# Second stage of a fused attention kernel: the order of the work on four engines, and the engine of one copy

## The chip, the cores and the metric

The kernel is one program on one NeuronCore of a Trainium2 chip. The metric is its device time in microseconds (us). A core has several engines with queues of their own, each strictly in order: TensorE (PE in the profile, with its weight loads as PEld), VectorE (DVE), ScalarE (ACT), GpSimd (POOL), and SyncE (SP), which here only issues DMAs. They wait for each other through semaphores.

## The reference

```python
x = x + attention(layernorm(x))            # (8, 512, 128), 16 heads of 64, causal, full length
y = layernorm(x)
for l in range(6):                         # this loop is the second stage
    q, k, v = heads(shift_tokens(y) @ Wqkv[l])            # 128 -> 3 * 1024
    q = rotary(l2norm(q) * q_scale[l]); k = rotary(l2norm(k) * k_scale[l])
    p = softmax(mask(8.0 * q @ k_of_own_and_previous_window))  # windows of 32 tokens
    y = (p @ v) @ Wo[l] + y
    z = layernorm(shift_tokens(y)) * g[l] + b[l]
    a, gate = split(z @ W1[l] + b1[l])                    # 128 -> 2 * 341
    y = (a * gelu(gate)) @ W2[l] + b2[l] + y
out = x + y
```

## The kernel before

All data are fp32; the projections multiply high and low parts (three matmuls, helper `product`). The first stage is the causal attention; the change leaves it as it is. The second stage works through 48 **items**, one for each of the 6 layers and 8 batch rows. An item has 4 tiles of 128 tokens, and each tile two **units** of 8 heads, so an item has 8 units; the program calls the work of one unit's period a **slot** (`slot(n, i)`, i from 0 to 7; `unit(n, i + k)` is the unit k later).

A slot doesn't do all of one unit. It is a software pipeline written out by hand, the same on every engine, with each step on the unit that is due. For slot i of the version before:

- projection of queries and keys, `project_qk` (L395 to L397) for unit i+4, into PSUM banks pj0 (k=0, queries) and pj1 (k=1, keys); ScalarE squares them (`square`, L1231), VectorE multiplies by the rotary tables (`rotate`, L941 and L942) and sums the squares (`sum_squares`, L953); GpSimd adds the rotated halves (`add`, L1386)
- ScalarE takes the inverse norm of a tile (`inverse_norm`, L1241 and L1243, in even slots, after VectorE has clipped the sums, L957), and GpSimd multiplies by it (`normalise`, L1396)
- `turn_qk` (L693) transposes keys (k=1) and queries (k=0) of unit i+1 on TensorE into bank px; ScalarE copies the even keys (`copy_even_keys`, L1255) and the queries (`copy_queries`, L1265), VectorE the odd keys (`copy_odd_keys`, L991)
- `score` (L606 the mask, L610 the products) of unit i; VectorE's `row_max` (L963), ScalarE's eight `exponentials` (L1291), VectorE's `inverse_sum` (L971), GpSimd's `divide` (L1403); then `turn` (L621) transposes these probabilities into bank pt, and **`copy_turned`** (L979, VectorE) copies them to SBUF, as pT
- `project_v` of unit i+2, also into pj0 and pj1, is copied by ScalarE (`copy_v`, L1278) and spread by DMAs (L343); `weigh` (L639) of unit i-2 multiplies with pT (the value weights are already folded with Wo), and in odd slots `copy_y`, `turn_y` (L647) and `add_attention` (L1006) add a tile to y

The **feed-forward** of item n-1 is threaded through slots 1 to 7 of item n by `ffn_share(n, k)`: mean and variance by matmuls (L386, L390), `inverse_deviation` (L1134, L1136), three `ffn_gate` matmuls (L703) with ScalarE copies (L1301), one Gelu over 128x1536 between two loads of ScalarE's function table (L1305, L1306), three `ffn_up` (L710) with VectorE products (L1044), three `ffn_down` (L715) and `add_ffn` (L1049).

The order on an engine is exactly the order of the code; nothing schedules it. Item 0 has no feed-forward to carry, items 1 and later have. Two lines say where a score waits and where the probabilities are copied:

```python
pe.wait_ge(S["kq_out"], 2 * u + 2)              # score: both ScalarE copies of px done
dve.tensor_copy(pT[:, i % 2], pt[:]).then_inc(S["pt_out"], 1)   # copy_turned
```

## Time and profile before

| | |
|---|---|
| time, median of 3 runs (lowest to highest) | 4901.71 us (4876.02 to 4909.82) |
| the profiled execution: its own time, its span | 4879.75 us, 4878.1 us |
| PE, PEld busy in the span | 84%, 60% |
| DVE, ACT, POOL busy in the span | 70%, 65%, 48% |
| mean granted clock of PE | 0.962 |

The profile is one execution. A share of busy time is a mean over both stages, and the end of a PE matmul is modelled, so that PE's share isn't the share of its peak.

### The profile page before, as it was taken

Reading aid. Unit: us, or ns where it says so; the run is one execution under the profiler, and the core shown is the slowest. Engines: PE = TensorE matmul, PEld = TensorE weight load, DVE = VectorE, ACT = ScalarE, POOL = GpSimd, SP = SyncE. Lnnn points to the kernel's source line nnn. Section 1 sums busy time; section 2 is a strip of 40 time slices with the busy share of each in tenths; the row PEclk is TensorE's granted clock in tenths of the full one; section 3 lists DMA queues with packets and bytes.
Section 4 is the critical chain, followed back from the end, with each engine's and each line's share of the span. In section 5 each row is a group of like instructions: output and inputs, shape, how many; then the busy total and the mean of one; then the engine's idle time right before and its main releaser. Section 6 shows DMA issues by size and latency. Waiting matters only on the chain.

```text
span 4878.1 us, 137383 instructions
## 1 busy us (share of the span) xinstructions
PE 4088.5 (84%) x44560; PEld 2909.7 (60%) x44560; DVE 3399.7 (70%) x7019; ACT 3150.6 (65%) x10869; POOL 2360.0 (48%) x2203
## 2 busy tenths in 40 slices
PE   7888888878888888888888888888888888888887
PEld 5666666656656565555556555655655665556654
DVE  6666666667777677777777777777777777677764
ACT  4555555547666666767666666667666666667665
POOL 2000000026565656566656566565565566656653
PEclk9999999999999999999999999999999999999998
DMA  1111111112222322223222222222232222322222
GB/s 36 58 58 47 57 46 51 46 44 61 56 52 56 86 60 56 54 53 90 59 54 53 54 72 70 57 56 56 52 87 60 52 56 55 84 61 54 55 52 66
DMA packets 218120, 284.07 MB, mean 58 GB/s; under 512 B 70356, under 2 KB 88146, under 8 KB 217810
## 3 DMA queue, kind: packets, MB, share of 16 engines
q1 hardware_dynamic: 204754, 254.52, 20.9%
q0 software_dynamic: 13056, 25.17, 1.8%
q8 instruction: 224, 3.67, 0.3%
q14 instruction: 86, 0.70, 0.1%
HBM read 48.79 MB, written 29.36 MB: 16 GB/s over the span
## 4 chain that ended last, share of the span: by engine, by line
issue 39%; PE 27%; POOL 16%; ACT 10%; DVE 5%; DMA 1%; ACTq 0%; POOLq 0%; SPq 0%; DVEq 0%
POOL qkn L1396 7%; POOL qkn L1386 5%; PE ps L610 4%; PE po L639 4%; ACT pp L1291 4%; PE pj L395 3%; PE pj L397 2%; PE pj L396 2%; POOL pp L1403 2%; PE px L693 2%; DVE n L953 2%; ACT qv L1265 2%; PE ps L606 2%; PE po L715 2%; PE pt L621 2%
## 5 line engine op out<-in xcount | busy, mean ns | idle before, releaser
L1386 POOL TENSOR_TENSOR qkn<-qkn,rot 128x512 f32<-128x512 f32 x768 | 980.9, 1277 | 1505.1 <-DVE rot L942 1504.5
L1291 ACT ACTIVATE pp<-ps,nm 128x64 f32<-128x64 f32 x3072 | 930.8, 313 | 485.0 <-DVE nm L963 484.4
L395 PE MATMUL pj<-w_hl,x_lo 128*128 128x512 f32 x1600 | 844.9, 528 | 54.0 <-ACT qv L1278 41.7
L1396 POOL TENSOR_TENSOR qkn<-qkn,rn 128x512 f32<-128x512 f32 x768 | 801.0, 1043 | 2.8 <-ACT rn L1243 2.4
L1231 ACT ACTIVATE sq<-pj 128x512 f32<-128x512 f32 x768 | 465.7, 606 | 327.7 <-PE pj L397 219.8
L941 DVE TENSOR_TENSOR qkn<-pj,tab_c 128x512 f32<-128x512 f32 x768 | 526.8, 686 | 189.5 <-ACT sq L1231 159.3
L396 PE MATMUL pj<-w_hl,x_hi 128*128 128x512 f32 x1600 | 636.1, 398 | 0.0
L397 PE MATMUL pj<-w_hl,x_hi 128*128 128x512 f32 x1600 | 636.0, 398 | 0.0
L1291 ACT ACTIVATION_READ_ACCUMULATOR pp<-ps,nm 128x1 f32 x3072 | 632.4, 206 | 0.0
L1278 ACT ACTIVATE qv<-pj 128x512 f32<-128x512 f32 x768 | 455.4, 593 | 209.3 <-PE pj L397 207.9
L963 DVE TENSOR_REDUCE nm<-ps 128x8 f32<-128x512 f32 x384 | 265.6, 692 | 401.3 <-PE ps L610 401.2
L942 DVE TENSOR_TENSOR rot<-pj,tab_s 128x512 f32<-128x512 f32 x768 | 523.3, 681 | 0.0
L693 PE MATMUL px<-identf,qkn 128*128 128x128 f32 x3072 | 477.1, 278 | 32.9 <-POOL qkn L1396 26.6
L953 DVE TENSOR_REDUCE n<-sq 128x8 f32<-128x512 f32 x768 | 488.5, 678 | 1.5
L693 PEld LDWEIGHTS px<-identf,qkn 128*128 128x128 f32 x3072 | 360.2, 141 | 216.5 <-issue 128.5
L1160 ACT ACTIVATE pp<-ps,nm_a 128x128 f32<-128x128 f32 (+3 forms) x512 | 265.2, 523 | 334.5 <-DVE nm_a L841 334.5
L639 PE MATMUL po<-vw,pp 128*32 128x128 f32 x12288 | 444.2, 291 | 25.3 <-issue 24.5
L610 PE MATMUL ps<-k_bd,qv 128*32 128x128 f32 x12288 | 451.6, 294 | 0.0
L395 PEld LDWEIGHTS pj<-w_hl,x_lo 128*128 128x128 f32 x1600 | 305.1, 191 | 240.0 <-issue 132.8
L991 DVE COPY k_bd<-px 64x512 f32<-64x512 f32 x384 | 266.7, 695 | 221.0 <-PE px L693 220.5
L1403 POOL TENSOR_TENSOR pp<-pp,ri 128x512 f32<-128x512 f32 x384 | 402.8, 1049 | 16.7 <-DVE ri L971 16.7
L610 PEld LDWEIGHTS ps<-k_bd,qv 128*32 128x32 f32 x12288 | 378.2, 119 | 48.6 <-issue 10.7
(133 smaller groups left out, 7326.5 us busy)
## 6 DMA issues: line engine op xcount, KB each, us to landing
vw<-qv SPq DMA_DIRECT2D x3072, 64.0 KB, 2.0
wsplit<-w_hl SPq DMA_DIRECT2D x48, 512.0 KB, 3.1
w_hl<-wsplit POOLq DMA_DIRECT2D x48, 512.0 KB, 4.8
raw<-in_Wqkv SPq DMA_DIRECT2D x24, 256.0 KB, 2.8
sq<-in_Wqkv SPq DMA_DIRECT2D x6, 512.0 KB, 3.8
w_ffn<-in_Wo SPq DMA_DIRECT2D x6, 512.0 KB, 5.0
x_tok<-in_x SPq DMA_DIRECT2D x8, 256.0 KB, 4.9
x<-xin SPq DMA_DIRECT2D x8, 256.0 KB, 2.2
```

What stands on the lines that cost most here:

```text
L395: pe.matmul(bank, a_lo, b_hi, start=True, stop=False)
L396: pe.matmul(bank, a_hi, b_hi, start=False, stop=False)
L397: return pe.matmul(bank, a_hi, b_lo, start=False, stop=True)
L610: m = pe.matmul(bank[rows, j * P:(j + 1) * P], qT[:, t % 2, 4 * o + j, rows], window_keys(t, 4 * o + j, w), start=False, stop=True, skip_g ...
L639: m = pe.matmul(py[rows, 0:E], pT[:, i % 2, (2 * f + q) * P + w * WINDOW:(2 * f + q) * P + (w + 1) * WINDOW], vw[:, slot % TILES, blk, (2 ...
L693: m = pe.transpose(px[:, j * P:(j + 1) * P], qkn[:, t % 2, 2 * o + k, j * P:(j + 1) * P], identf[:])
L941: dve.tensor_tensor(qkn[:, t % 2, 2 * o + k].rearrange("p (h d) -> p h d", d=D), heads, tc, ALU.mult)
L942: dve.tensor_tensor(rot[:, k].rearrange("p (h s j) -> p h s j", s=2, j=D // 2), swapped, ts, ALU.mult).then_inc(S["rotated"], 1)
L953: dve.tensor_reduce(n2[:, t % 2, lo:lo + 8], sq[:, k].rearrange("p (h d) -> p h d", d=D), AX_X, ALU.add).then_inc(S["summed"], 1)
L1291: m = act.activation(v[:, h], ps[i % 2][:, h * D:(h + 1) * D].rearrange("p (f k) -> p f k", f=2), ACT.Exp, bias=nm[:, i % 2, h:h + 1], acc ...
L1386: pool.tensor_tensor(v, v, rot[:, k], ALU.add).then_inc(S["added"], 1)
L1396: pool.tensor_tensor(v, v, rn[:, t, lo:lo + 8].unsqueeze(2).to_broadcast([P, 8, D]), ALU.mult).then_inc((S["q_normed"], S["k_normed"])[k], 1)
```

## The change

On all four compute engines the second stage's slot is written in another order. **TensorE**: the keys' transposes come right behind the scores, the queries' transposes ahead of `turn` and of both query and key projections, `weigh` between the two value projections. **ScalarE**: the even keys' copy first, the queries' copy and the inverse norm ahead of both squares; it also gets `copy_turned`, an ACTIVATE with the function Copy between the last exponentials and the second square. **VectorE**: loses `copy_turned`; `inverse_sum` now follows one slot later, behind the first `rotate`, and the odd keys' copy goes ahead of `sum_squares`. **GpSimd**: `divide` first; `normalise` works on unit i+2 in place of i+1.

The feed-forward's steps get named places in the slot, and reach from slot 1 of the next item to slot 2 of the one after (numbered 8, 9, 10). The eleven matmuls stand one by one: mean in slot 2 ahead of the queries' transposes, variance and gate 0 in 3, gates 1 and 2 in 4, up 0 and 1 in 5, up 2 in 6, and down 0, 1 and 2 in slots 7, 8 and 9. ScalarE has `inverse_deviation` in slot 3 behind the first two exponentials, gate copies in 3, 4 and 4, the Gelu with its two table loads at the end of slot 4; VectorE has `ffn_scale` in 3 and the products in 5, 5 and 6 and `add_ffn` in 10, behind `rotate`. The mean waits for that `add_ffn`. Item 1 is written out ahead of the loops, and three slots are added at the end.

```diff
+            def ffn_down(n, i):
+                if i == 0:
+                    pe.wait_ge(S["prod"], n * HCH + HCH)
+                m = pe.matmul(pf[:], w2[0:HROWS[i], i], hidden[0:HROWS[i], i], start=(i == 0), stop=(i == HCH - 1))
+                if i == HCH - 1:
+                    m.then_inc(S["w2_mm"], 1)
...
+                if at == (2, "values"):
                     pe.wait_ge(S["ln_lead"], n + 1)
                     pe.wait_ge(S["ln_lag"], n + 1)
+                    if past(n):
+                        pe.wait_ge(S["y2"], n)
                     mean(pf, n + 2 * BATCH)
...
+                elif at == (7, "keys"):
+                    ffn_down(n, 0)
+                elif at == (8, "weigh"):
+                    ffn_down(n, 1)
+                elif at == (9, "score"):
+                    ffn_down(n, 2)
...
                 after, ahead, beyond = unit(n, i + 1), unit(n, i + 2), unit(n, i + 4)
+                def ffn(place):
+                    ffn_share(n - 2, i + UNITS, place)
+                    ffn_share(n - 1, i, place)
                 if held(here[0]):
                     score(*here)
+                ffn("score")
+                if held(after[0]):
+                    turn_qk(*after, 1)
+                ffn("keys")
+                if held(ahead[0]):
+                    project_v(*ahead, 0)
                 if held(earlier[0]):
                     weigh(*earlier)
-                if held(ahead[0]):
-                    project_v(*ahead, 0)
-                if held(after[0]):
-                    turn_qk(*after, 1)
+                ffn("weigh")
                 if held(ahead[0]):
                     project_v(*ahead, 1)
+                ffn("values")
+                if held(after[0]):
+                    turn_qk(*after, 0)
+                ffn("queries")
                 if held(last[0]):
                     turn(*last)
                 if held(earlier[0]) and i % 2 == 1:
                     turn_y(earlier[0], earlier[1] // 2)
-                if held(n - 1):
-                    ffn_share(n - 1, (i, 0))
                 if held(beyond[0]):
                     project_qk(*beyond, 0)
-                if held(after[0]):
-                    turn_qk(*after, 0)
+                ffn("project")
                 if held(beyond[0]):
                     project_qk(*beyond, 1)
-                if held(n - 1):
-                    ffn_share(n - 1, (i, 1))
...
             def slot(n, i):
                 here, last, earlier = unit(n, i), unit(n, i - 1), unit(n, i - 2)
                 after, passed, beyond = unit(n, i + 1), unit(n, i + 3), unit(n, i + 4)
+                def ffn(place):
+                    ffn_share(n - 2, i + UNITS, place)
+                    ffn_share(n - 1, i, place)
                 if held(here[0]):
                     row_max(*here)
                 if held(passed[0]):
                     rotate(*passed, 1)
+                ffn("rotary")
+                if held(last[0]):
+                    inverse_sum(*last)
+                if held(after[0]):
+                    copy_odd_keys(*after)
+                ffn("keys")
+                if held(passed[0]):
+                    sum_squares(*passed, 0)
+                ffn("early")
                 if held(earlier[0]) and i % 2 == 1:
                     copy_y(earlier[0], earlier[1] // 2)
-                if held(after[0]):
-                    copy_odd_keys(*after)
-                if held(last[0]):
-                    copy_turned(*last)
+                if held(passed[0]):
+                    sum_squares(*passed, 1)
+                ffn("sums")
+                if i in (3, 7) and held(n + 1):
+                    split_for_qkv(n + 1, i // 4)
                 if held(earlier[0]) and i % 2 == 1:
                     add_attention(earlier[0], earlier[1] // 2)
-                if held(n - 1):
-                    ffn_share(n - 1, (i, 0))
-                if held(passed[0]):
-                    sum_squares(*passed, 0)
-                    sum_squares(*passed, 1)
-                if i in (3, 7) and held(n + 1):
-                    split_for_qkv(n + 1, i // 4)
-                if held(n - 1):
-                    ffn_share(n - 1, (i, 1))
+                ffn("late")
                 if held(beyond[0]):
                     rotate(*beyond, 0)
-                if held(here[0]):
-                    inverse_sum(*here)
...
+            def copy_turned(n, i):
+                u = n * UNITS + i
+                act.wait_ge(S["pturned"], u + 1)
+                if past(u - 1):
+                    act.wait_ge(S["pv"], u - 1)
+                act.activation(pT[:, i % 2], pt[:], ACT.Copy).then_inc(S["pt_out"], 1)
...
             def slot(n, i):
-                here, after, ahead, beyond = unit(n, i), unit(n, i + 1), unit(n, i + 2), unit(n, i + 4)
-                if held(n - 1) and i in (3, 4):
-                    ffn_share(n - 1, (i, 0))
+                here, last, after, ahead, beyond = unit(n, i), unit(n, i - 1), unit(n, i + 1), unit(n, i + 2), unit(n, i + 4)
+                if held(after[0]):
+                    copy_even_keys(*after)
                 if held(here[0]):
                     exponentials(*here, 0, 2)
+                ffn_share(n - 1, i, "early")
+                if held(here[0]):
+                    exponentials(*here, 2, 4)
                 if held(ahead[0]):
                     copy_v(*ahead, 0)
                 if held(here[0]):
-                    exponentials(*here, 2, 4)
-                if held(after[0]):
-                    copy_even_keys(*after)
+                    exponentials(*here, 4, 6)
                 if held(ahead[0]):
                     copy_v(*ahead, 1)
-                if held(here[0]):
-                    exponentials(*here, 4, 6)
-                if held(n - 1) and i not in (3, 4):
-                    ffn_share(n - 1, (i, 0))
-                if held(n - 1):
-                    ffn_share(n - 1, (i, 1))
+                if held(after[0]):
+                    copy_queries(*after)
+                if i % 2 == 0 and held(ahead[0]):
+                    inverse_norm(ahead[0], ahead[1] // 2)
                 if held(beyond[0]):
                     square(*beyond, 0)
+                ffn_share(n - 1, i, "queries")
                 if held(here[0]):
                     exponentials(*here, 6, 8)
-                if held(after[0]):
-                    copy_queries(*after)
+                if held(last[0]):
+                    copy_turned(*last)
+                ffn_share(n - 1, i, "late")
                 if held(beyond[0]):
                     square(*beyond, 1)
-                if i % 2 == 0 and held(ahead[0]):
-                    inverse_norm(ahead[0], ahead[1] // 2)
-                if held(n - 1):
-                    ffn_share(n - 1, (i, 2))
+                ffn_share(n - 1, i, "end")
...
             def slot(n, i, layer=None):
-                last, after, passed, beyond = unit(n, i - 1), unit(n, i + 1), unit(n, i + 3), unit(n, i + 4)
-                if held(after[0]):
-                    normalise(*after, 1)
+                last, ahead, passed, beyond = unit(n, i - 1), unit(n, i + 2), unit(n, i + 3), unit(n, i + 4)
                 if held(last[0]):
                     divide(*last)
-                if held(after[0]):
-                    normalise(*after, 0)
+                if i in (2, 6) and held(n + 1):
+                    shift_for_qkv(n + 1, i // 4)
                 if held(passed[0]):
                     add(*passed, 1)
-                if i in (2, 6) and held(n + 1):
-                    shift_for_qkv(n + 1, i // 4)
+                if held(ahead[0]):
+                    normalise(*ahead, 1)
                 if i == 1 and held(n - 1):
                     shift_for_ffn(n - 1)
+                if held(ahead[0]):
+                    normalise(*ahead, 0)
                 if held(beyond[0]):
                     add(*beyond, 0)
```

**How instructions move, TensorE.** The end of slot 6 of item 0, from `turn` (L621) or the queries' transposes (L693) to the next slot's scores (L606), before:

```order
L621 MATMUL pt<-identf,pp 128x128 x4
L395 MATMUL pj<-w_hl,x_lo 128x512
L396 MATMUL pj<-w_hl,x_hi 128x512
L397 MATMUL pj<-w_hl,x_hi 128x512
L693 MATMUL px<-identf,qkn 128x128 x4
L395 MATMUL pj<-w_hl,x_lo 128x512
L396 MATMUL pj<-w_hl,x_hi 128x512
L397 MATMUL pj<-w_hl,x_hi 128x512
L606 MATMUL ps<-band,identb 32x512 x4
```

and with the change:

```order
L693 MATMUL px<-identf,qkn 128x128 x4
L621 MATMUL pt<-identf,pp 128x128 x4
L395 MATMUL pj<-w_hl,x_lo 128x512
L396 MATMUL pj<-w_hl,x_hi 128x512
L397 MATMUL pj<-w_hl,x_hi 128x512
L395 MATMUL pj<-w_hl,x_lo 128x512
L396 MATMUL pj<-w_hl,x_hi 128x512
L397 MATMUL pj<-w_hl,x_hi 128x512
L606 MATMUL ps<-band,identb 32x512 x4
```

Behind the queries' transposes stood one projection (L395 to L397) ahead of the next scores, and now `turn` and two projections stand there.

**ScalarE.** Slot 1 of item 1, from the copy of the second half of the values (qv<-pj) to the second square (sq<-pj), before:

```order
L1278 ACTIVATE qv<-pj 128x512
L1291 ACTIVATE pp,rs<-ps,nm 128x2x32 x2
L1228 ISA
L1230 REGISTER_ALU
L1231 ACTIVATE sq<-pj 128x512
L1291 ACTIVATE pp,rs<-ps,nm 128x2x32 x2
L1262 REGISTER_ALU
L1265 ACTIVATE qv<-px 128x512
L1228 REGISTER_ALU
L1231 ACTIVATE sq<-pj 128x512
```

and with the change, where L1301 is the values' copy, L1288 the queries' copy, L1254 a square, L1323 two exponentials and L1310 the turned probabilities' copy:

```order
L1301 ACTIVATE qv<-pj 128x512
L1285 REGISTER_ALU
L1288 ACTIVATE qv<-px 128x512
L1251 ISA
L1253 REGISTER_ALU
L1254 ACTIVATE sq<-pj 128x512
L1323 ACTIVATE pp,rs<-ps,nm 128x2x32 x2
L1310 ACTIVATE pp<-pt 128x512
L1251 REGISTER_ALU
L1254 ACTIVATE sq<-pj 128x512
```

The queries' copy (qv<-px) moved ahead of the first square and the exponentials, and the copy from pt is new.

**VectorE.** Slot 4 of item 0, from the row maximum to the end of the slot, before:

```order
L963 TENSOR_REDUCE nm<-ps 128x8
L941 TENSOR_TENSOR qkn<-pj,tab_c 128x512
L942 TENSOR_TENSOR rot<-pj,tab_s 128x512
L991 COPY k_bd<-px 64x4x128
L979 COPY pp<-pt 128x512
L953 TENSOR_REDUCE n<-sq 128x8 x2
L957 TENSOR_SCALAR n<-n 128x32
L941 TENSOR_TENSOR qkn<-pj,tab_c 128x512
L942 TENSOR_TENSOR rot<-pj,tab_s 128x512
L971 RECIPROCAL ri<-rs 128x8
```

and with the change, where L983 is the row maximum, L961 and L962 are `rotate`, L1003 the odd keys, L973 and L977 the sums of squares:

```order
L983 TENSOR_REDUCE nm<-ps 128x8
L961 TENSOR_TENSOR qkn<-pj,tab_c 128x512
L962 TENSOR_TENSOR rot<-pj,tab_s 128x512
L991 RECIPROCAL ri<-rs 128x8
L1003 COPY k_bd<-px 64x4x128
L973 TENSOR_REDUCE n<-sq 128x8 x2
L977 TENSOR_SCALAR n<-n 128x32
L961 TENSOR_TENSOR qkn<-pj,tab_c 128x512
L962 TENSOR_TENSOR rot<-pj,tab_s 128x512
```

The copy from pt is gone from ahead of the sums of squares, and the reciprocal (L971, above as the slot's last row) now stands behind the first `rotate` of the next slot.

## Rows read from the trace of the kernel before

**Rows 1.** Waits from 2000 to 4000 us: who waited for whom, us, times, longest.

```profile
PE ps L606 <- ACT qv L1265: 146.1, 151, 2.2
```

**Rows 2.** All row maxima (durations, first and last start), and the first of item 1.

```profile
L963 DVE TENSOR_REDUCE nm<-ps x384: 691/692/693, 1085.7 to 4825.1; 128x8 f32<-128x512 f32 x192
...
1149.72 0.69 DVE L963 TENSOR_REDUCE nm<-ps 128x8 f32<-128x512 f32 x1
```

**Rows 3.** Windows, an item without feed-forward, one with: PE, PEld, DVE, ACT, POOL, clock, DMA.

```profile
1093.29:1158.31 65.02, 52.39 (x719) 40.76 (x723) 50.75 (x97) 46.75 (x184) 45.03 (x43) 1.00 0.27 65
1171.48:1249.63 78.15, 66.81 (x763) 47.17 (x762) 56.70 (x106) 53.58 (x194) 47.48 (x45) 0.96 0.23 55
```

**Rows 4.** Timeline of slot 5 of item 0: start, us, engine, line, tiles, idle before.

```profile
1124.30 0.40 PE L606 MATMUL ps<-band,identb 128*32 128x512 bf16 x4 [1.31 <-ACT qv L1265]
...
1124.42 0.19 DVE L971 RECIPROCAL ri<-rs 128x8 f32<-128x8 f32 x1
...
1125.40 1.05 PE L639 MATMUL po<-vw,pp 128*32 128x128 f32 x32
1125.65 0.69 DVE L963 TENSOR_REDUCE nm<-ps 128x8 f32<-128x512 f32 x1 [1.04 <-PE ps L610]
...
1126.38 0.51 PE L395 MATMUL pj<-w_hl,x_lo 128*128 128x512 f32 x1
...
1126.83 1.05 POOL L1403 TENSOR_TENSOR pp<-pp,ri 128x512 f32<-128x512 f32 x1
1126.86 0.68 DVE L942 TENSOR_TENSOR rot<-pj,tab_s 128x512 f32<-128x512 f32 x1
...
1127.19 0.60 PE L693 MATMUL px<-identf,qkn 128*128 128x128 f32 x4
...
1127.60 0.50 PE L395 MATMUL pj<-w_hl,x_lo 128*128 128x512 f32 x1
...
1128.40 0.60 PE L621 MATMUL pt<-identf,pp 128*128 128x128 f32 x4
1128.46 0.58 ACT L1255 ACTIVATE k_bd<-px 64x512 f32<-64x512 f32 x1
...
1128.86 0.48 PE L395 MATMUL pj<-w_hl,x_lo 128*128 128x512 f32 x1
...
1129.03 0.69 DVE L979 COPY pp<-pt 128x512 f32<-128x512 f32 x1 [0.51 <-PE pt L621]
...
1129.65 0.60 PE L693 MATMUL px<-identf,qkn 128*128 128x128 f32 x4
...
1129.84 1.27 DVE L953 TENSOR_REDUCE n<-sq 128x8 f32<-128x512 f32 x2
...
1130.00 0.48 PE L395 MATMUL pj<-w_hl,x_lo 128*128 128x512 f32 x1
...
1130.61 0.60 ACT L1231 ACTIVATE sq<-pj 128x512 f32<-128x512 f32 x1 [0.50 <-DVE n L953]
...
1131.68 0.60 ACT L1265 ACTIVATE qv<-px 128x512 f32<-128x512 f32 x1
...
1132.34 0.40 PE L606 MATMUL ps<-band,identb 128*32 128x512 bf16 x4 [1.39 <-ACT qv L1265]
```

**Rows 5.** PE timeline at the three `ffn_down` matmuls, item with feed-forward.

```profile
2554.84 2.74 PE L715 MATMUL po<-hidden,w_ffn 128*128 128x512 f32 x6
2557.02 0.80 PE L395 MATMUL pj<-w_hl,x_lo 128*128 128x512 f32 x1
```

**Rows 6.** ACT timeline around a Gelu.

```profile
2531.37 1.28 ACT L1305 ACT_TABLE_LOAD   x1
2532.67 1.49 ACT L1305 ACTIVATE hidden<-hidden 128x1536 f32<-128x1536 f32 x1
2534.17 1.28 ACT L1306 ACT_TABLE_LOAD   x1
2535.47 0.31 ACT L1291 ACTIVATE pp<-ps,nm 128x64 f32<-128x64 f32 x1
```

78 lines of the change are left out of this document (40 added, 38 removed).

## Prediction, made before the changed kernel had run

> **What bounds the kernel now.** I read the second stage first, since the change leaves the first alone. The row maximum occurs once a slot, so its starts clock the stage: 384 of them from 1085.7 to 4825.1 us [rows 2]. Item 1 starts at 1149.72, so item 0, which carries no feed-forward, took 64.0 us (8.0 a slot), and the 375 slots from there to the last took 3675.4 us, 9.80 a slot or 78.4 us an item. The two windows [rows 3] show that no engine is full: without feed-forward, 65.0 us hold 50.8 of DVE, 46.8 of ACT and 45.0 of POOL; with it, 78.2 us hold 56.7, 53.6 and 47.5. So the bound is a loop of waits, and the list of waits names its end: the first matmul of the scores waits for ScalarE's copy of the queries, 151 times in 2000 us, 146.1 us in total [rows 1].
>
> One slot shows the loop [rows 4]. PE starts `score` at 1124.30 and issues its last projection at 1130.00. With starts as marks PE needs 1.10 for the scores, 0.98 `weigh`, 0.81 a value projection, 0.41 the keys' transposes, 0.80 the second value projection, 0.46 `turn` with `turn_y`, 0.79 a query projection, 0.35 the queries' transposes, and about 0.80 for the last: 6.50 us. The next scores start at 1132.34, 8.04 after the first, behind 1.39 of idle time charged to the queries' copy. That copy (1131.68) is late because it stands behind the first square, whose row says that it waited 0.50 us for the sums of squares (1129.84), and these stood behind `copy_turned` (1129.03), itself waiting 0.51 us for `turn`. So: PE turns, DVE copies, DVE sums, ACT squares, ACT exponentials, ACT copies the queries, PE scores.
>
> **The change, part by part.** I lay out a slot of the changed order from these rows, zero being the start of `score`.
>
> *The cut loop.* The scores take 1.10 and the keys' transposes follow; they are ready 0.60 later, at about 1.7. Values, `weigh`, values: 1.10 + 0.41 + 0.81 + 0.98 + 0.80 = 4.10. There the queries' transposes need the even keys copied (1.7 + 0.58 = 2.3, as ACT now does them first) and the odd ones (below). They are ready at 4.10 + 0.60 = 4.7, and ScalarE copies them before any square. The next scores come only after `turn` and two projections, 6.5 or later. The 1.39 us wait ends.
>
> *What is late next.* VectorE's chain: row maximum at 1.35 (1125.65 - 1124.30), second rotary product 1.21 later and 0.68 long, so 3.24; the second value projection wants it at 3.3. The reciprocal of the last unit, now here, is 0.19, then `divide` on POOL 1.05, and `turn` can start at 4.5, with handoffs 4.6; PE gets there at 4.10 + 0.35 = 4.45. Then 0.46 and two projections of 0.8: 6.65. The odd keys are done at about 3.4 + 0.69 = 4.1. All four marks lie within 0.2 us of PE's own time, so I take 6.7 us a slot in place of 6.50: 8 x 6.7 = 53.6 an item against 64.0. Bounds: 6.5 if nothing waits (52.0) and 7.2 if each of these handoffs costs 0.15 more (57.6).
>
> *The copy on ScalarE.* No row shows this copy there; the nearest are the queries' copy, the same shape from PSUM, 0.60, and VectorE's own, 0.69 [rows 4]. I take 0.60, 0 to 0.69 as bounds, since starts of such instructions can overlap the end of the one before. ACT's load becomes 46.75 / 8 + 0.60 = 6.44 a slot. It starts at 1.7 and would be done at 8.2, before the next slot's keys at 6.7 + 1.7 = 8.4. So the copy is hidden by 0.2 us, in slots with nothing else. Without that cover it costs 8 x 0.6 = 4.8 an item. Behind it in the queue stand the second square and the next even keys; for the square wait VectorE's `rotate` at 1.35 + 0.61 of the next slot, 8.66 against 8.2. VectorE loses 0.69 a slot: nothing by itself, but the sums no longer wait for `turn`.
>
> *Norms two units ahead.* In even slots ScalarE waits for the clipped sums: odd keys 4.1, sums 1.27, clip 0.2, so 5.6, and its own arrival is at about 5.6 too (8.2 less the square, two exponentials, copy and square behind it, some 0.65 each). The first query projection to be squared ends at 5.9 anyway, so I count nothing. POOL then has both `normalise` done a slot ahead of need: nothing. POOL's own load is 45.0 / 8 = 5.6 of 6.7.
>
> *The feed-forward on PE.* Three matmuls were busy for 2.74, and the next began 2.18 after the first [rows 5]: 0.73 to 0.91 each, I take 0.85. Eleven are 9.4 us (8.0 to 10.0). They are work for PE, the fullest engine, so all of it counts, in place of the 78.4 - 64.0 = 14.4 that it costs now; waits for the norm, the gate copies and the products go where each partner now has half a slot. Each moved wait looks met: the mean's new wait for `add_ffn` has it done at about 4.0 against 4.10; down 2 is issued a slot before that. `turn_y` in slot 3 comes 0.5 late behind `ffn_scale`.
>
> *The Gelu.* Load, Gelu, load run from 2531.37 to 2535.47, 4.10 us [rows 6]. Slot 4 is 6.7 + 1.7 long on PE, 8.4. ACT does 1.7 + 6.44 + two gate copies 1.2 + 4.10 = 13.4, and should begin slot 5 at 8.4 + 1.7 = 10.1: 3.3 late. The even keys then are ready at 1.7 + 3.3 + 0.6 = 5.6 in slot 5, and PE wants them at 4.10 + 0.85 = 4.95. That costs 0.7, and the projections behind the late value copies 0.4 more: 1.1 us. Bounds: 0 and the full 3.3.
>
> The Trainium skill has a price against this: "ScalarE: Activation LUTs", section "What ACT_TABLE_LOAD costs", gives a drain of 1.38 us besides the 1.28 of each switch. Here the Gelu starts 0.02 us behind its load's end, and the next exponential 0.02 behind the second [rows 6], so the trace doesn't agree.
>
> *Sum.* 53.6 + 9.4 + 1.1 + 0.6 (`turn_y` and small change) = 64.7 us an item against 78.4: 13.7 x 46.9 items = 643. Item 0: 64.0 - 53.6 = 10. The tail behind the last row maximum, 4878.1 - 4825.1 = 53 us, is one feed-forward's chain and final DMAs; the added slots hold nothing else: 0. The granted clock, 0.96 in an item with feed-forward against 1.00 in one without [rows 3], should come near 1.00, since long idle stretches go; I counted at full clock already. So 4879.75 - 653 = 4227 on the profiled execution. The median of the three runs lies 22 us above that execution; I add about half: **4240 us**. From the bounds, with not all at one end at once: an item of 62.2 (16.2 x 46.9 + 12 = 772 less, 4108, so 4120) to 68.5 (9.9 x 46.9 + 6 = 470 less, 4410).
>
> **Rivals.** *1. ScalarE becomes the bound.* For: it is late after the Gelu and has 0.2 us to spare elsewhere; in-order queues lose more than a layout on paper shows: now it idles 18.3 of 65.0 us. Against: most of that idling hangs on the loop that is cut. If 1.0 us of idling a slot stays, a slot is 7.44, 59.5 an item; with 9.4 of feed-forward and the 4.1 of the Gelu not hidden, 73.0. Then 5.4 x 46.9 + 4 = 257 less: about 4630, and this family reaches from 4410 to 4700.
>
> *2. The table switch has a hidden drain.* This is a mechanism of this kernel if something other than the gaps in rows 6 is held up, and there are two switches a Gelu. By the rows alone the bound is the uncovered block, 3.3 in place of 1.1: 2.2 x 46.9 = 103 more, 4340. It lies in the range. (By the figure of the Trainium skill's "ScalarE: Activation LUTs", section "What ACT_TABLE_LOAD costs", two drains would be an estimated 2.8 us an item, 129 us in all; the trace doesn't agree so far.)
>
> *3. Slower: the norm's wait.* Place: ScalarE, even slots. `inverse_norm` stood last in the slot; now squares, two exponentials and `copy_turned` queue behind it, for them `rotate`, and for that PE's banks. It decides the time when the clipped sums come later than laid out. To lose 1% (49 us, 1.0 an item) an item must last 79.4, 14.7 above 64.7, so each of four even slots 3.7 more: sums clipped at 9.3 in place of 5.6. At 4.5 late it would be 18.0 an item: 82.7, 4.3 x 46.9 = 202 slower, 5080. For: VectorE's queue ahead of it holds five steps. Against: none of them waits for ScalarE's work in the same slot.
>
> *4. The order isn't what binds,* and the loop closes at the old length through something not seen (a DMA of the values, say): within 1%, 4880 to 4930. The listed order shows that the steps did move.
>
> **How the numbers follow.** The forecast with its own range, 4120 to 4410, gets 0.73, rival 2 inside it 0.04, rival 1 0.16, slower 0.04, no change 0.03. To leave no more than 2 in 10 out the range goes a little into rival 1: **4110 to 4520**. Measurements of this kernel tell about 1%. Faster by more than that 0.93, within it 0.03, slower 0.04.
>
> **What would show it.** Row maxima 6.6 to 6.9 us apart in slots without feed-forward, and an item of about 65; the scores' wait for the queries' copy almost gone; slot 5 to 6 about 9.5 us, the longest; a granted clock of 0.98 or more; 384 ScalarE copies from pt of 0.60; PE 90% busy or more. Wrong would be ScalarE with next to no idle time and PE waiting for its copies in ordinary slots (rival 1), or waits of ScalarE for the clipped sums over 1 us (rival 3).

## The result, and the profile after

The changed kernel took 4688.16 us (median of 4, 4658.02 to 4702.34) against 4894.78 us (median of 4) for the kernel before: a ratio of 0.957, interval 0.951 to 0.963. It is faster, as forecast, but by 207 us and not by 655, and the time lies outside the range of 4110 to 4520. The profiled execution of the changed kernel took 4658.02 us, its fastest.

The page of the changed kernel, its engines, its instruction queue (packets, MB), the end of the chain and three groups (busy, mean ns | idle before):

```profile
PE 4112.5 (88%) x44560; PEld 2879.3 (62%) x44560; DVE 3365.9 (72%) x6635; ACT 3335.4 (72%) x11253; POOL 2414.3 (52%) x2203
q8 instruction: 411, 6.73, 0.6%
PE 56%; issue 26%; DVE 7%; ACT 6%; POOL 4%; DVEq 1%; DMA 1%; SPq 0%; ACTq 0%; POOLq 0%
L1430 POOL TENSOR_TENSOR qkn<-qkn,rn 128x512 f32<-128x512 f32 x768 | 816.3, 1081 | 270.8 <-ACT rn L1266 270.8
L1323 ACT ACTIVATE pp<-ps,nm 128x64 f32<-128x64 f32 x3072 | 919.0, 309 | 17.4 <-DVE nm L983 16.3
```

Its row maxima, which answer to [rows 2]; and, in the group view of 1500 to 4500 us, ScalarE's new copy:

```profile
L983 DVE TENSOR_REDUCE nm<-ps x384: 679/681/694, 1087.3 to 4599.7; 128x8 f32<-128x512 f32 x192
```

```profile
L1310 ACT ACTIVATE pp<-pt 128x512 f32<-128x512 f32 x323 | 195.6, 606 | 0.0
```

The same 384 maxima now span 3512.4 us in place of 3739.4. Items 1 to 46 last 73.9 us on average (from the start of item 1's first row maximum, 1146.8, to that of item 47, 4545.0), against 78.4 before and 64.7 forecast. Item 0, without feed-forward, takes 59.5 us, 7.44 a slot, where 6.6 to 6.9 was the sign given. The list of waits has another head. Waits of PE from 2000 to 4000 us (in total, times, longest), to be read against [rows 1]:

```profile
PEld ps L606 <- issue: 134.2, 215, 3.7
...
PE po L647 <- DVE y_tok L1012: 61.1, 27, 4.2
PE ps L606 <- issue: 54.3, 21, 3.3
...
PE ps L610 <- issue: 44.9, 21, 2.7
...
PE px L693 <- ACT k_bd L1278: 21.0, 27, 0.8
```

The wait for the queries' copy is gone altogether. In its place stand `turn_y`'s wait for the copied output, once an item, and "issue" at the scores: time in which PE waited for nothing that another engine does. ("Issue" has 26% of the chain at the end of the page too, but it had 39% before, so that share by itself points at nothing.)

**Where it goes inside an item.** Not all items are alike. Item 20 is one of those that follow the layout best. PE's timeline, the starts of its scores:

```profile
2546.36 0.40 PE L606 MATMUL ps<-band,identb 128*32 128x512 bf16 x4
...
2554.96 0.40 PE L606 MATMUL ps<-band,identb 128*32 128x512 bf16 x4
...
2562.65 0.40 PE L606 MATMUL ps<-band,identb 128*32 128x512 bf16 x4
...
2570.22 0.40 PE L606 MATMUL ps<-band,identb 128*32 128x512 bf16 x4
...
2581.72 0.40 PE L606 MATMUL ps<-band,identb 128*32 128x512 bf16 x4
...
2590.11 0.40 PE L606 MATMUL ps<-band,identb 128*32 128x512 bf16 x4
...
2599.88 0.40 PE L606 MATMUL ps<-band,identb 128*32 128x512 bf16 x4
...
2607.40 0.40 PE L606 MATMUL ps<-band,identb 128*32 128x512 bf16 x4
...
2615.03 0.40 PE L606 MATMUL ps<-band,identb 128*32 128x512 bf16 x4
```

The differences are the slots, beside the layout of the prediction (6.70, plus 0.85 for each feed-forward matmul, plus 0.5 in slot 3 and 1.1 in slot 5):

| slot | 0 | 1 | 2 | 3 | 4 | 5 | 6 | 7 | item |
|---|---|---|---|---|---|---|---|---|---|
| laid out | 7.55 | 7.55 | 7.55 | 8.90 | 8.40 | 9.50 | 7.55 | 7.55 | 64.6 |
| item 20 | 8.60 | 7.69 | 7.57 | 11.50 | 8.39 | 9.77 | 7.52 | 7.63 | 68.7 |

Six slots are right within 0.3 us. The excess is 1.05 in slot 0 and 2.6 in slot 3. PE's timeline has one long wait in each, for the rotary product and for the copied output:

```profile
2549.04 0.51 PE L395 MATMUL pj<-w_hl,x_lo 128*128 128x512 f32 x1 [0.82 <-DVE rot L962]
...
2579.19 0.33 PE L647 MATMUL po<-identf,y_tok 128*128 128x128 f32 x1 [1.93 <-DVE y_tok L1012]
```

Of 46 such items only a few are this short: between most, PE stands still. The jump back from item 11 to item 12, on PE's timeline:

```profile
1948.95 0.40 PE L397 MATMUL pj<-w_hl,x_hi 128*128 128x512 f32 x1
1951.95 0.40 PE L606 MATMUL ps<-band,identb 128*32 128x512 bf16 x4 [2.61 <-issue]
1952.17 0.62 PE L610 MATMUL ps<-k_bd,qv 128*32 128x128 f32 x16
1954.72 1.08 PE L610 MATMUL ps<-k_bd,qv 128*32 128x128 f32 x16 [1.93 <-issue]
...
1958.06 1.93 PE L639 MATMUL po<-vw,pp 128*32 128x128 f32 x32
```

PE idles 2.61 and 1.93 us, for no one, within the first 6 us of the loop's body; then `weigh` takes 1.93 where it took 1.08 a slot before. Windows ahead of the gaps and behind them (PE, PEld, DVE, ACT, POOL, clock, DMA):

```profile
1940.00:1949.00 9.00, 9.00 (x104) 6.64 (x102) 7.08 (x14) 7.42 (x28) 7.39 (x8) 1.00 0.32 76
...
1955.00:1960.00 5.00, 5.00 (x56) 3.40 (x48) 4.05 (x8) 2.82 (x14) 2.07 (x2) 0.52 0.01 3
```

The granted clock is 1.00 (2.4 GHz) up to the gaps and 0.52, near its lower level of 1.2 GHz, for some 5 us behind them. Between item 20 and 21 nothing of the kind stands. PE's loop makes 45 passes (items 2 to 46) and so 44 jumps back. In the row maxima, 34 of the 44 look like the first case: slot 7 takes 11.9 to 14.2 us where it takes 8.6 without, and slot 0 behind it 8.7 to 10.0 instead of 7.7. Each of these 34 jumps goes with nine packets of 16 KB on the queue "instruction"; the other ten go with none. So three causes were open: PE's loop, the 2.6 in slot 3 and the 1.05 in slot 0.

### The profile page after: what moved, and what is told of

Its sections match the earlier page's. It is cut to its first block, busy times and chain, and to the rows that moved or that the text cites. A ratio compares the mean times of both kernels' runs of the same rounds, so it can differ in the third digit from the quotient of the medians.

```text
span 4656.3 us, 137192 instructions
## 1 busy us (share of the span) xinstructions
PE 4112.5 (88%) x44560; PEld 2879.3 (62%) x44560; DVE 3365.9 (72%) x6635; ACT 3335.4 (72%) x11253; POOL 2414.3 (52%) x2203
## 4 chain that ended last, share of the span: by engine, by line
PE 56%; issue 26%; DVE 7%; ACT 6%; POOL 4%; DVEq 1%; DMA 1%; SPq 0%; ACTq 0%; POOLq 0%
PE pj L395 8%; PE px L693 7%; PE pj L397 6%; PE po L639 6%; PE pj L396 6%; PE ps L610 6%; PE po L715 3%; PE pt L621 3%; PE po L703 3%; PE ps L606 2%; DVE rot L962 2%; PE po L710 2%; DVE xn L1047 1%; ACT hidden L1337 1%; ACT L1338 1%
## 5 line engine op out<-in xcount | busy, mean ns | idle before, releaser
L1430 POOL TENSOR_TENSOR qkn<-qkn,rn 128x512 f32<-128x512 f32 x768 | 816.3, 1081 | 270.8 <-ACT rn L1266 270.8
L1323 ACT ACTIVATE pp<-ps,nm 128x64 f32<-128x64 f32 x3072 | 919.0, 309 | 17.4 <-DVE nm L983 16.3
L395 PE MATMUL pj<-w_hl,x_lo 128*128 128x512 f32 x1600 | 887.6, 555 | 30.9 <-DVE rot L962 19.1
L961 DVE TENSOR_TENSOR qkn<-pj,tab_c 128x512 f32<-128x512 f32 x768 | 526.9, 686 | 447.5 <-ACT sq L1254 442.3
L397 PE MATMUL pj<-w_hl,x_hi 128*128 128x512 f32 x1600 | 645.4, 403 | 0.0
L396 PE MATMUL pj<-w_hl,x_hi 128*128 128x512 f32 x1600 | 642.1, 401 | 0.0
L1323 ACT ACTIVATION_READ_ACCUMULATOR pp<-ps,nm 128x1 f32 x3072 | 630.8, 205 | 0.0
L1254 ACT ACTIVATE sq<-pj 128x512 f32<-128x512 f32 x768 | 464.6, 605 | 201.3 <-PE pj L397 191.3
L1301 ACT ACTIVATE qv<-pj 128x512 f32<-128x512 f32 x768 | 459.2, 598 | 132.8 <-PE pj L397 129.5
L693 PE MATMUL px<-identf,qkn 128*128 128x128 f32 x3072 | 498.2, 286 | 51.8 <-ACT k_bd L1278 34.9
L962 DVE TENSOR_TENSOR rot<-pj,tab_s 128x512 f32<-128x512 f32 x768 | 522.9, 681 | 0.0
L973 DVE TENSOR_REDUCE n<-sq 128x8 f32<-128x512 f32 x768 | 506.3, 680 | 10.4
L693 PEld LDWEIGHTS px<-identf,qkn 128*128 128x128 f32 x3072 | 362.0, 144 | 240.4 <-issue 141.3
L610 PE MATMUL ps<-k_bd,qv 128*32 128x128 f32 x12288 | 427.2, 280 | 71.6 <-issue 71.6
L395 PEld LDWEIGHTS pj<-w_hl,x_lo 128*128 128x128 f32 x1600 | 312.3, 195 | 242.3 <-issue 175.1
L1278 ACT ACTIVATE k_bd<-px 64x512 f32<-64x512 f32 x384 | 226.9, 591 | 325.0 <-PE px L693 320.8
L610 PEld LDWEIGHTS ps<-k_bd,qv 128*32 128x32 f32 x12288 | 357.6, 112 | 113.8 <-issue 79.5
L639 PEld LDWEIGHTS po<-vw,pp 128*32 128x32 f32 x12288 | 329.2, 114 | 154.7 <-issue 149.9
```

The costliest lines, as they stand in the source:

```text
L395: pe.matmul(bank, a_lo, b_hi, start=True, stop=False)
L396: pe.matmul(bank, a_hi, b_hi, start=False, stop=False)
L397: return pe.matmul(bank, a_hi, b_lo, start=False, stop=True)
L610: m = pe.matmul(bank[rows, j * P:(j + 1) * P], qT[:, t % 2, 4 * o + j, rows], window_keys(t, 4 * o + j, w), start=False, stop=True, skip_g ...
L639: m = pe.matmul(py[rows, 0:E], pT[:, i % 2, (2 * f + q) * P + w * WINDOW:(2 * f + q) * P + (w + 1) * WINDOW], vw[:, slot % TILES, blk, (2 ...
L693: m = pe.transpose(px[:, j * P:(j + 1) * P], qkn[:, t % 2, 2 * o + k, j * P:(j + 1) * P], identf[:])
```

## Experiments

All times are medians, all ratios against the kernel before on the same chip, with 95% interval. "Straight" means that PE's loop over the items is written out; the other engines keep their loops.

**1. PE's loop written out.** In the changed kernel, in the kernel before, and half of it (two items a pass):

```diff
-            with pe.Fori(2, LAST) as n:
+            for n in range(2, LAST):
                 item(n)
```
```diff
-            with pe.Fori(2, LAST) as n:
-                item(n)
+            item(2)
+            with pe.Fori(0, (LAST - 3) // 2) as j:
+                item(2 * j + 3)
+                item(2 * j + 4)
```

> The changed kernel with TensorE's second-stage loop written out (items 2 to 46 as straight code; the other engines keep their loops, and the work and its order are the same). Theory A (what the traces suggest): the jump back at the end of TensorE's loop body costs an item some 6 us whenever the instructions must be fetched anew, which 34 of 45 items of the changed kernel show (8.6 becomes 12.9, 7.7 becomes 9.6), so straight code gives 34 x 5.9 = 200 us back: a ratio to before of about 0.915, 4480 us, and no slot 7 over 9 us except at a layer's end. Rival B: the gap at the loop's end is something else, another engine's branch or the DMAs of the values, and it stays: ratio 0.957, as the changed kernel. Rival C: straight code fetches all its instructions all the time and the fetches disturb others: slower than the changed kernel, over 0.96.

> The kernel before with TensorE's second-stage loop written out in the same way. Theory A: before, TensorE waited for the queries' copy at a slot's start anyway, and only 15 of 46 items show fetches, with some 2 us (7.9 becomes 9.6 to 11.6, of which 1.4 comes back in the next slots); so 15 x 2 = 30 us: ratio 0.993. If so, the change lost about 170 us of its gain to the loop. Rival B: no effect, 1.00. Rival C: slower, over 1.01.

> The changed kernel with two items in each pass of TensorE's loop, so 22 jumps back in place of 45. Theory A, with a price for each jump: if each of the 22 now has to fetch (the body is twice as long), 22 x 5.9 = 130 us against 200: ratio 0.943, 4615 us. A variant of A, in which a body that is short enough is sometimes kept and a longer one never: all 22 jumps show the gap and all items show fetches. Rival B: 0.957 with gaps at every item's end.

Measured: the changed kernel straight 4465.79 us, **0.914** [0.910, 0.918]; the kernel before straight 4828.81, **0.988** [0.985, 0.992]; pairs 4610.45, **0.943** [0.940, 0.947]. Straight, most items of the changed kernel take 68.7 us; each fetches six or seven blocks of 16 KB, and slot 7 is 8.6 every time. In pairs every jump back has its gap (slot 7 of 13.5 to 14.7 us) and the boundary in the middle of the body has none (8.6). So it is the jump that costs, not the fetching: 222 us in the changed kernel, 66 in the one before (62 against the looped executions on the same chip). The like comparison of the two orders is then 4465.79 against 4828.81: the change is worth 363 us, of which the loop hid 156.

**2. What decides whether a jump fetches.** A body that leaves out three quarters of `weigh`'s matmuls (24 a slot, 192 an item, and as many weight loads; the expectation's 96 is wrong by that factor, its blocks are right), and the changed kernel once more.

```diff
-                for q in range(2):
-                    for f in range(2):
+                for q in range(1):
+                    for f in range(1, 2):
```

> Kernel: the changed kernel as it is (looped on PE) with three quarters of the weighing matmuls left out, so that PE's loop body holds some 96 fewer matmuls with their weight loads (about 1.5 instruction fetches of 16 KB less of the 6 to 7 that straight code needs an item). Theory A (whether a jump back stalls depends on how the body's length lies to the blocks that are held): the number of instruction fetches falls from 411 to under 300 and the gap behind slot 7 (12.3 to 14.2 us instead of 8.6) is gone in most items. Theory B (every body over some held part is fetched anew): 7 or more fetches at nearly every jump, and the gap of 4 to 6 us stays in most items. The leaving out itself makes an item up to 8 x 0.75 = 6 us shorter, so the time alone says little: 4300 to 4450 by B, 4100 to 4250 by A.

> Kernel: the changed kernel itself, unchanged, once more. PE's program is the same word for word in it and in the version with ffn_scale late, yet 34 of 45 jumps back fetched the body anew in the one and 44 in the other. Theory A (whether a jump fetches depends on the moment of the jump, not on where the body lies): the count differs again from 34, anywhere from 20 to 45, and the time follows it, about 4460 + 5.8 us a fetching jump: 4576 to 4721. Theory B (it is fixed by the program, and the other version's VectorE code moved something): again 34, at 4650 to 4665.

The page's line of the short body:

```profile
q8 instruction: 99, 1.62, 0.2%
```

Measured: 4416.57 us (one execution); items 4 to 46 show no fetch at all, and slot 7 is 8.5 or 8.6 in all of them: A, by the fetches and the gaps. By its time it is not: 4416.57 lies in B's range and over A's, because an item didn't get 6 us shorter. It takes 68.5 us, against 68.7 with all of `weigh` and straight code: what PE no longer does it now waits, 2.5 us for the copied output in slot 3 (1.9 with all of it) and 1.7 for the even keys in slot 5 (0.8). So PE's own work isn't the only bound of the new order.

The changed kernel again: 4729.69 us (9 over A's range), 501 packets, and all 44 jumps fetch nine blocks, where the same program had 34. Its time is 71.7 us longer; 6.3 of that lie ahead of the first row maximum, and 65 for 10 jumps more are 6.5 each. So the count isn't fixed by the program: B is out. This fits the spread: the changed kernel's executions lie 44 us apart, and straight 10. That the changed body is only just too long to be held is argued from the shorter body alone, and what tips a jump is not settled. Before the change 14 of 45 jumps fetched.

The Trainium skill has this in "Runtime: NRT & Kernel Launch", section "Instruction fetch mechanics": code is fetched in sequence in blocks of 16 KB, and a branch to a target that is no longer held waits for its fetch. The traces agree, with packets of 16 KB and about 6 us a jump: the profiled execution is 195.7 us over the straight one, 5.8 for each of its 34 jumps, and the second one 267.4, 6.1 for each of 44. The page gives no price.

**3. Slot 3: `ffn_scale` later on VectorE.** Looped as the changed kernel, then straight.

```diff
-                elif at == (3, "early"):
+                elif at == (3, "sums"):
                     ffn_scale(n)
```

> The changed kernel with VectorE's ffn_scale in slot 3 behind copy_y and the second sum of squares (place sums) in place of ahead of them (place early). Theory: in slot 3 TensorE waits 2.3 us for the copied y tile, since copy_y stands behind the scaling, which itself waits for the inverse deviation; moved, that wait goes and the gate matmul waits less than 1 us, so slot 3 falls from 10.5 to about 9: 46 x 1.5 = 70 us less, ratio 0.943. Rival: the gate matmul takes the wait over in full, slot 3 stays at 10.5 and the ratio at 0.957.

> TensorE written out as in the first experiment, and ffn_scale behind copy_y as in the fourth. In the fourth's trace slot 3 fell from 10.5 to 9.8 and slot 4 from 8.4 to 8.1, but more of its jumps fetched than in the changed kernel. Without jumps the full 1.0 to 1.6 us an item should show: 46 to 70 us less than 4466, ratio 0.903. Rival: the two don't add up, since in the first experiment slot 3 has no wait that a jump could hide; then 0.914.

Measured: looped 4655.44, **0.952** [0.949, 0.956]; straight 4396.65, **0.899** [0.897, 0.901], with items of 67.7 us. The looped version missed its expectation because all 44 of its jumps fetched (501 packets); the slots changed alike in both. Slot 3 fell from 11.50 to 10.51: `turn_y` had waited 1.93 us for `copy_y`, which stood behind `ffn_scale`. In the kernel before, `ffn_scale` stood behind `copy_y` too, so it was the change that brought this wait: 69 us by the two straight versions. What was left of slot 3, on PE's timeline of the straight version:

```profile
2471.37 0.66 PE L693 MATMUL px<-identf,qkn 128*128 128x128 f32 x4 [0.21 <-POOL qkn L1430]
2472.33 1.13 PE L390 MATMUL po<-hidden,mean_w 128*128 128x512 f32 x2 [0.30 <-ACT hidden L1152]
...
2478.67 1.10 PE L703 MATMUL po<-xn,w_ffn 128*128 128x512 f32 x2 [0.94 <-DVE xn L1049]
```

The keys' transposes wait for the norm 0.21, the variance for its square 0.30, the first gate matmul for the scaled norm 0.94: 1.45 of the 1.6 over the layout.

**4. VectorE's steps beside GpSimd's `normalise`.** The group view of VectorE from 1500 to 4500 us (mean ns behind the comma), before:

```profile
L1016 DVE TENSOR_TENSOR x_lo<-yT,x_hi 64x256 fp32r<-64x256 f32 x76 | 31.7, 417 | 10.8
...
L1035 DVE TENSOR_TENSOR xn<-xn,hidden 128x512 f32<-128x512 f32 x38 | 26.3, 692 | 1.2
L1014 DVE TENSOR_SCALAR x_hi<-yT 64x256 fp32r x76 | 22.1, 291 | 2.4
```

and the same steps in the changed kernel:

```profile
L1047 DVE TENSOR_TENSOR xn<-xn,hidden 128x512 f32<-128x512 f32 x40 | 75.2, 1880 | 0.0
...
L1028 DVE TENSOR_TENSOR x_lo<-yT,x_hi 64x256 fp32r<-64x256 f32 x80 | 58.2, 727 | 11.4
L1026 DVE TENSOR_SCALAR x_hi<-yT 64x256 fp32r x80 | 57.0, 712 | 2.5
```

These three lines of `ffn_scale` and `split_for_qkv` are the same instructions, and on average 1.7 to 2.7 times as long. The 2.7, of the multiply L1047, is the mean of two kinds: 1.56 us in ordinary items and up to 4.16 in the five at a layer's end. Of the other two lines, `ffn_scale`'s second step went from 546 to 883, and the split's last (L1029) stayed at 423. The multiply ran beside GpSimd's addition of the rotated halves, the other long ones beside its `normalise`. The experiment leaves out seven eighths of the normalise multiplication in slots 3 and 7 (straight, scale late); the next one puts the split behind the rotary products.

```diff
-                v = qkn[:, t % 2, 2 * o + k].rearrange("p (h d) -> p h d", d=D)
+                heads = 1 if i in (1, 5) else 8
+                v = qkn[:, t % 2, 2 * o + k].rearrange("p (h d) -> p h d", d=D)[:, 0:heads]
```
```diff
-                if i in (3, 7) and held(n + 1):
-                    split_for_qkv(n + 1, i // 4)
                 ...
                 if held(beyond[0]):
                     rotate(*beyond, 0)
+                if i in (3, 7) and held(n + 1):
+                    split_for_qkv(n + 1, i // 4)
```

> Kernel: the straight-code version with ffn_scale late (ratio 0.899, items of 67.7 us), in which GpSimd's normalise multiplies only one head of eight (64 of 512 columns) in slots 3 and 7; the rest of that multiplication is left out. Theory A (VectorE's steps are long there because the normalise runs beside them): the split's first half comes back from 0.71 to 0.29 us, its second from 0.74 to 0.42, the clip and the square-sum steps to their own lengths, and slots 3 and 7 get 0.5 to 1.2 us shorter each: 1 to 2.4 us an item, 47 to 110 us, ratio 0.877 to 0.889. Theory B (the lengths come from something else, a DMA or VectorE itself): durations and slot lengths stay, ratio 0.897 to 0.901. Theory C: durations come back but the slots stay, since PE's own work or ScalarE sets them: 0.895 to 0.90.

> Kernel: the same version (0.899, 67.7 us) with VectorE's split of the next item's input (slots 3 and 7) put behind the rotary products that PE's projections wait for, instead of ahead of them. Theory A (in slot 7 PE's second query projection waits for the rotary product, which stands behind the lengthened split: 0.82 us of wait there before): slots 3 and 7 get 0.5 to 0.9 us shorter each, 1.0 to 1.8 us an item, 47 to 85 us, ratio 0.882 to 0.890. Theory B (slot lengths there are PE's own work): no change, 0.897 to 0.901. Against it: the split then meets the next slot's row maximum and could delay that by up to 1 us.

One line of each version's split (ns minimum/median/maximum), first with the whole normalise, then with one head:

```profile
L1026 DVE TENSOR_SCALAR x_hi<-yT x96: 291/1073/1142, 1072.9 to 4288.4; 64x256 fp32r x90, 64x256 fp32r<-64x256 f32 x6
```

```profile
L1026 DVE TENSOR_SCALAR x_hi<-yT x96: 291/334/386, 1072.9 to 4200.0; 64x256 fp32r x90, 64x256 fp32r<-64x256 f32 x6
```

Measured: one head 4311.99, **0.880** [0.876, 0.883]; items of 66.3. The split's durations come back, slot 0 falls from 8.60 to 7.56 (the layout's 7.55) and slot 3 from 10.51 to 10.13: A. What is removed is GpSimd's own time as well, but PE's 0.82 us wait for the rotary product in slot 0 was the only one there, and that product stood behind the split. The multiply of `ffn_scale` had come back already by its later place (681 at the median in both versions). Item 0, without feed-forward, falls from 59.5 us in the changed kernel to 55.4.

The split last gave 4427.73, **0.903** [0.900, 0.907]: 31 us worse, a miss. VectorE at the end of its slot 7 there:

```profile
2454.22 0.68 DVE L962 TENSOR_TENSOR rot<-pj,tab_s 128x512 f32<-128x512 f32 x1
2454.93 0.29 DVE L1026 TENSOR_SCALAR x_hi<-yT 64x256 fp32r x1
2455.36 1.29 DVE L1028 TENSOR_TENSOR x_lo<-yT,x_hi 64x256 fp32r<-64x256 f32 x1
2456.67 0.42 DVE L1029 TENSOR_TENSOR x_lo<-yT,x_hi 64x256 fp32r<-64x256 f32 x1
2457.12 0.69 DVE L983 TENSOR_REDUCE nm<-ps 128x8 f32<-128x512 f32 x1
```

The wait went from the rotary product to the next row maximum, behind a split that is as long there (1.29), as the expectation's last sentence feared.

**5. Each part of the change undone, or done alone.** All straight. The norms one half tile ahead again (GpSimd's old slot order); the queries' copy on ScalarE behind the first square and the last exponentials again; `copy_turned` on VectorE again, behind its late steps; and, in the kernel before, `copy_turned` alone moved to ScalarE (the reverse of the third edit below, without the change's order).

```diff
+                if held(after[0]):
+                    normalise(*after, 1)
                 if held(last[0]):
                     divide(*last)
+                if held(after[0]):
+                    normalise(*after, 0)
                 ...
-                if held(ahead[0]):
-                    normalise(*ahead, 1)
-                if held(ahead[0]):
-                    normalise(*ahead, 0)
```
```diff
-                if held(after[0]):
-                    copy_queries(*after)
                 ...
                     exponentials(*here, 6, 8)
+                if held(after[0]):
+                    copy_queries(*after)
```
```diff
-                act.activation(pT[:, i % 2], pt[:], ACT.Copy).then_inc(S["pt_out"], 1)
+                dve.tensor_copy(pT[:, i % 2], pt[:]).then_inc(S["pt_out"], 1)
```

> Kernel: the straight-code version of the changed kernel (first experiment, ratio 0.914, items of 68.7 us) with GpSimd's slot order alone put back: the normalise steps work one half tile ahead again and in their old places. Theory A (the norms two ahead cover a wait): PE's transposes of the next keys now wait for GpSimd's normalise, which would have to follow ScalarE's norm within the slot; 0.5 to 1.5 us a slot more in the slots behind which the norm is new (every second), so 2 to 6 us an item, 100 to 280 us, ratio 0.935 to 0.97. Theory B (what GpSimd's order costs is contention with VectorE, and the cover is worth nothing): the normalise moves away from VectorE's feed-forward steps in slots 3 and 7, and the item comes to 67 to 68.5, ratio 0.90 to 0.914.

> TensorE written out, the changed order, but on ScalarE the queries' copy back behind the first square and the last exponentials (ahead of copy_turned), as it was before the change. Theory A: this copy's place is what cut the loop; it would end at about 7.7 us after the start of the scores in place of 5.3, where TensorE wants it at 6.7: 1.0 us a slot, 8 an item, 375 us more than 4466: ratio 0.99. Rival B: TensorE's new order alone (two projections and turn behind the queries' transposes) gives enough cover: below 0.93.

> TensorE written out, the changed order kept, but copy_turned back on VectorE, placed late in the slot (ahead of rotate on query data). It tells what the engine of this copy is worth. Theory A: the order is what counts and the copy is hidden on either engine: 0.914, within 0.004. Rival B: ScalarE is close to its limit (it works 78% of the time, and the Gelu makes it late), so the 0.6 us off its slot shorten slot 5 by up to 1 us and others a little: 46 to 100 us less, ratio 0.895 to 0.905. Rival C: VectorE is the tighter one, since rotate in turn holds TensorE's banks: 0.5 us a slot in odd slots, 90 us more, 0.93.

> The kernel before with TensorE written out, and only copy_turned moved to ScalarE, behind the queries' copy and ahead of the second square. Before, the sums of squares stood behind this copy on VectorE, and the first square and the queries' copy behind the sums. Theory A: with the copy gone from there the sums start at most 1.2 us earlier, the queries' copy some 0.5 to 1.0 earlier, and each slot gets about 0.5 to 0.8 us shorter: 46 x 5 = 230 us off 4829, ratio 0.94. Rival B: the order of ScalarE alone holds the queries' copy (the last exponentials stand ahead of it), and the added 0.6 eats the rest: ratio 0.985 to 0.99, as without the move. Rival C: the late copy delays weigh: over 1.0.

| kernel | us | ratio | beside |
|---|---|---|---|
| norms late | 5308.50 | 1.084 [1.079, 1.088] | +843 over 4465.79 |
| queries' copy late | 4761.02 | 0.974 [0.972, 0.976] | +295 over 4465.79 |
| `copy_turned` on VectorE | 4489.23 | 0.918 [0.916, 0.920] | +23 over 4465.79 |
| before, `copy_turned` on ScalarE | 4724.02 | 0.966 [0.964, 0.968] | -105 from 4828.81 |

Waits from 2000 to 4000 us with the norms late, then with the queries' copy late:

```profile
PEld px L693 <- POOL qkn L1430: 527.1, 183, 4.6
...
PE px L693 <- POOL qkn L1430: 465.2, 183, 4.3
```

```profile
PEld ps L606 <- ACT qv L1288: 324.8, 211, 2.2
...
PE ps L606 <- ACT qv L1288: 233.4, 211, 1.8
```

The norm's lead is the largest cover in the new order: PE asks for the keys straight behind the scores, and with the norm one half tile ahead it waits 2.5 us each time (465.2 / 183), and 843 / 47 = 18 us an item are lost. Both theories had bounded that too low. The edit is GpSimd's whole old order, with `divide` behind a `normalise` again; PE shows no other wait than this one in these 2000 us. The same trace has VectorE's steps back at their old lengths (multiply 693 ns, split 292 and 418), with VectorE's own new order kept: it takes GpSimd's new order to stretch them. The queries' copy late brings back the very wait of [rows 1], larger (233.4 in place of 146.1); its forecast was 0.99. `copy_turned` alone gave about what A and B had between them. In the changed order the copy isn't quite free on ScalarE: on VectorE slot 5, behind the Gelu, is 9.29 in place of 9.77, but slot 0 is 9.21 in place of 8.62. (The 23 us are small: the two intervals touch, though no execution of the one is as fast as any of the other.) The parts don't add up: 843, 295 and 23 are prices with everything else in place, and the whole is 363.

**6. The feed-forward, and the best version.** The last part, undone for the three down matmuls; the first gate matmul behind slot 3's last projection; both together. All straight with the scale late.

```diff
-                elif at == (7, "keys"):
-                    ffn_down(n, 0)
-                elif at == (8, "weigh"):
-                    ffn_down(n, 1)
-                elif at == (9, "score"):
-                    ffn_down(n, 2)
+                elif at == (7, "queries"):
+                    ffn_down(n, 0)
+                    ffn_down(n, 1)
+                    ffn_down(n, 2)
                 ...
-                elif at == (10, "rotary"):
+                elif at == (7, "late"):
                     add_ffn(n)
```
```diff
-                elif at == (3, "project"):
+                elif at == (3, "end"):
                     ffn_gate(n, 0)
```

> Kernel: the same version (0.899, 67.7 us), with the three matmuls of the feed-forward's second product in a row in slot 7 again and their addition in slot 7 too, instead of spread over slots 7, 0 and 1. Theory A (PE's work is the same wherever it stands, 3 x 0.85 us; only waits count): slot 7 gets 1.7 us longer and slots 0 and 1 0.85 shorter each, the item stays within 0.5 us, ratio 0.896 to 0.903. Theory B (a block of 2.6 us on PE starves ScalarE and VectorE, and the addition of 0.75 delays VectorE's rotary product in the slot that also has the split): 1 to 3 us an item more, ratio 0.908 to 0.928.

> Kernel: the straight-code version with ffn_scale late (0.899, items of 67.7 us; by PE's own slots 8.60 7.69 7.57 10.51 8.40 9.78 7.52 7.63), with the first gate matmul behind slot 3's second query projection instead of ahead of it, and its copy on ScalarE one place later. Theory A (slot 3 is 1.6 us over the layout because the gate waits for the scaled norm, 0.9 of busy-less time on PE there): the projection fills that wait, slot 3 falls by 0.5 to 0.9 us, 24 to 42 us in all, ratio 0.890 to 0.895. Theory B (slot 3 is set by VectorE, whose scale step stands ahead of the rotary product that the next scores' bank needs): no change, 0.897 to 0.901.

> Kernel: straight code on PE, ffn_scale late, first gate matmul last in slot 3, the three down matmuls together in slot 7 with their addition: all edits that helped. By PE's own slots of the two runs before it (6.74 7.38 7.58 9.85 8.39 9.77 7.52 9.55 = 66.8 with the downs together; the late gate took 0.4 us from the item of 67.7). Theory A (the two gains are in different waits and add): 66.4 us an item, ratio 0.882 to 0.885. Theory B (both fill the same wait in slot 3, which the downs together have already cut from 10.51 to 9.85): 66.8, ratio 0.886 to 0.890.

| kernel | us | ratio | item, by row maxima |
|---|---|---|---|
| scale late (start) | 4396.65 | 0.899 [0.897, 0.901] | 67.7 |
| gate last | 4376.49 | 0.894 [0.891, 0.896] | 67.3 |
| downs together | 4348.70 | 0.888 [0.885, 0.890] | 66.8 |
| both | 4331.92 | **0.884** [0.882, 0.886] | 66.5 |

Spreading the down matmuls, with their addition two slots later, is the second part of the change that cost: 48 us, beside the 69 of `ffn_scale` ahead of `copy_y`. With them together PE's slots read 6.74 7.38 7.58 9.85 8.39 9.77 7.52 9.55 (0 to 7). Slots 7 and 0 take 16.29 where they took 16.23: the block stands where VectorE's long split delays the rotary products, and covers it (PE's wait of 0.82 us there is gone). Slot 1 is 0.3 and slot 3 is 0.66 shorter, with the addition (0.74 us on VectorE) out of slot 2; matmuls and addition were not moved apart, so what each gave is not shown. Both theories had missed this sign. The gate's gain is mostly in another wait and adds. The last version is 12% faster than the kernel before and 8% faster than the changed one.

## Why the prediction was right in sign and wrong in size

**The cut loop** held. The scores' wait for the queries' copy is gone, and putting that copy back late returned it (+295 us). "6.7 us a slot" held in six of eight slots of item 20 within 0.3 us, the handoffs assumed at about nothing included. In item 0, which has no feed-forward, it held in four; two others are 7.5, and the two behind a split 8.3 and 8.8.

**The copy on ScalarE** held: 606 ns against 600 laid out, 17.4 us of idle time ahead of all exponentials, and ScalarE is busy for 57.66 us in the 68.70 of item 20:

```profile
2547.90:2616.60 68.70, 64.61 (x764) 44.76 (x763) 55.49 (x99) 57.66 (x202) 47.76 (x43) 1.00 0.26 61
```

It is hidden but for slot 5; back on VectorE it costs 23 us. Rival 1 was wrong in cause, though its figures look right: it had 73.0 us an item and 7.44 a slot without feed-forward, and 73.9 and 7.44 were measured. That is chance. Its sign, PE waiting for ScalarE's copies in ordinary slots, is missing; the item fell to 69.7 by PE's loop alone, and item 0 to 55.4 with GpSimd's `normalise` cut, both with ScalarE's work unchanged.

**Norms two ahead** was counted at nothing, and as a step that adds no wait that held. What the trace of before couldn't tell is that this step is what lets PE ask for the keys early: 843 us with GpSimd's old order.

**The feed-forward on PE** held in duration: six slots with 1 or 2 of its matmuls agree with 0.85 each. "Each moved wait looks met" failed in slot 3.

**The Gelu** held. ScalarE's timeline in item 20, to be read beside [rows 6]; the even keys then make PE's transposes wait 0.77 us (0.7 forecast), and slot 5 is 9.77 against 9.50:

```profile
2591.47 1.28 ACT L1337 ACT_TABLE_LOAD   x1
2592.76 1.49 ACT L1337 ACTIVATE hidden<-hidden 128x1536 f32<-128x1536 f32 x1
2594.27 1.28 ACT L1338 ACT_TABLE_LOAD   x1
2595.56 0.59 ACT L1278 ACTIVATE k_bd<-px 64x512 f32<-64x512 f32 x1
```

No drain beyond the two loads is to be seen here either (0.01 to 0.02 us from each to the next).

**What failed.** An item was to be 64.7 us and is 73.9, so 9.2 too long. Straight, the average is 69.7 (row maxima again), and most items 68.7. This splits the 9.2:

1. *4.2: PE's jump back*, a term missing from the sum. It was in the trace of before, where 14 of 45 jumps fetched and the time fell by 66 us without the loop, but in the waits it reads "issue" and no step of the prediction looked at it. The change made it dearer: now 34 to 44 of 44 jumps fetch. That nothing else is late any more that could cover the gap is likely, but was not tried by itself.
2. *2.6: slot 3*, sized at 0.5 ("`turn_y` in slot 3 comes 0.5 late behind `ffn_scale`"). The order of the steps was right; `ffn_scale` was taken at before's duration, and here its two steps take 1.55 and 0.93 us in place of 0.69 and 0.55, so `turn_y` waits 1.93 and not 0.5. Moving it saves 1.0; most of the rest are the three waits shown above, the gate's for the scaled norm above all.
3. *1.05: slot 0*, not in the layout: the split, lengthened beside the normalise, delays the rotary product by which PE's projection gets its bank.
4. *0.35*: the other slots, 1 and 5 above all.
5. *1.0: items that differ*. In twelve of the straight version slot 3 is 12.1 us by the row maxima in place of 10.5. The steps of the other engines are as long as elsewhere, but PE's granted clock falls to 0.50 (1.2 GHz) behind the wait of 1.93; with `ffn_scale` late that wait is gone, and so are all twelve. At each end of a layer, five times, an item takes 73.5 to 75.3: there the multiply of `ffn_scale` takes 4.15 us, beside an addition and two `normalise` steps that GpSimd does in one go behind the issue of two weight DMAs. With `ffn_scale` late they still take 72.5 to 73.9; no run tried the DMAs' place.

Over 46 items that is 423 us. Item 0 adds 6: 59.5 us in place of 53.6, of which 4.1 go with the normalise beside the split (two versions whose edits don't touch item 0 have it at 58.3 and 58.4, so this is good to about 1). The working had come to 4227 for the profiled execution; 429 more are 4656, and it took 4658. That the two meet shows only that the split leaves nothing out, since its parts are read from these runs. The clock, forecast at 0.98 or more, was 0.959, and 0.979 straight. In the second stage it was at the lower level for 259 us, 225 of them at the 34 jumps and the rest in slot 3; straight for 68, all in slot 3. PE was to be busy for 90% or more: it was for 88%, and straight for 91%.

The range failed with the sum: its upper bound held every handoff late and the Gelu uncovered, all of them costs inside the layout, and none for what the layout left out.

## What to carry to other kernels

When a layout from an idle-rich trace is added up, look too at what the trace calls "issue" at a loop's back edge: a gap that hid behind other waits comes out once these are gone, and on the engine with the most instructions writing the loop out can be worth as much as the reordering (222 and 207 us here). Durations of VectorE's steps on SBUF hold only beside the GpSimd work they were measured with, so a step moved next to another one wants a price of its own. Undo the parts one by one in the new order: here the part that was counted at nothing carried most, and two parts cost.

## What the runs showed of the hardware that was not expected

- PE's jump back over a body of 6 to 7 blocks of 16 KB of code fetched at 14 of 45 jumps in one program, and at 34 and at all 44, nine blocks each, in two executions of another; there each such jump cost about 6 us, some of it at the lower clock. A body some 1.5 blocks shorter fetched nothing. Straight code fetched six or seven blocks an item, without a gap.
- VectorE's multiply on SBUF (128x512, f32) took 692 ns in the old order and 1556 (median; 1880 on average) beside GpSimd's work in the new one; a 64x256 `TENSOR_SCALAR` with one SBUF input 291 and then 712 on average (1073 at the median with `ffn_scale` late), and 334 (median) with GpSimd's multiplication cut to an eighth. Steps over 512 columns that read PSUM kept their 681 to 695 ns. The Trainium skill, "SBUF — State Buffer", section "SBUF: two separate sides", says that VectorE and GpSimd share a pair of ports which one of them holds for a whole instruction, VectorE only for an instruction with two SBUF inputs or in a mode that uses both ports. By that rule the trace agrees as far as it goes: the lengthened steps all read SBUF alone, and `sum_squares`, a reduction with one SBUF input, kept its 678 (now 680) ns. Which mode a step ran in, no trace shows.
